# A new table of slots in a two-block image kernel on one core

### Which function is being tuned?

```python
def _L0_conv_ref(x, Wc, bc, Wkk, bkk, Wck, bck, b_ad, Wf, bf):
    f = relu(einsum('oc,nchw->nohw', Wc, x) + bc)                # 128 -> 32 channels
    gk1 = relu(mean(x, axis=(2, 3)) @ Wc.T + bc)
    g_kern = (gk1[:, :, None] * Wkk + bkk).reshape(N, Cm, 3, 3)
    xm = x.reshape(N, C, 3, H // 3, 3, W // 3).max(axis=(3, 5))
    sk = relu(einsum('oc,nckl->nokl', Wc, xm) + bc)
    dynW = relu(einsum('oj,ncjkl->nockl', Wck, stack([g_kern, sk], 2)) + bck)
    y = conv3x3_per_image(f, dynW) + b_ad
    return einsum('oc,nchw->nohw', Wf, y) + bf                   # 32 -> 128 channels

def _L1_conv_ref(x, w_qkv, b_qkv, w_proj, b_proj):
    # 8x8 windows, 8 heads of 16; each window's 64 queries see the keys of its 3x3 windows
    q, k9, v9 = windows(x @ w_qkv.T + b_qkv)
    attn = softmax(where(vmask, (q * scale) @ k9.T, -1e9))
    return (attn @ v9) @ w_proj.T + b_proj

x = x + _L0_conv_ref(_gn(x), ...)
x = x + _L1_conv_ref(_gn(x), ...)
```

### What does the change do?

Only the numbers of the three tables change. `PLAN` gives the slots of the pieces, `MAX_AT` the number of maximum steps in each slot, `OUT_AT` the quarters of a step in which the products with v are issued. No instruction, shape, buffer or semaphore is added or taken away.

```diff
--- before.py
+++ after.py
@@ -150,60 +150,60 @@
 
 PLAN = {
     0: {
-        "NP": [0.6, 3, 3.7, 5, 5.5, 15.7],
-        "P2": [20.5, 25.1],
-        "XN0": [10.5, 10.9, 10.9],
-        "PN": [9.5],
-        "F": [11.1, 13.3, 15, 16.2, 21, 23.7],
-        "A": [10, 18.6],
-        "DYN": [24.5],
-        "COPY": [27.8],
-        "N0": [28.3, 28.7, 30.2, 43.1, 43.3, 46.3],
-        "Y": [27.5, 28.3],
-        "O": [29.9, 31.1, 32.2, 34.1, 38.8, 39, 41.7, 43.1],
-        "ST1": [32.5, 33.1, 39.3, 42.2, 44.1, 46.3],
-        "N1": [57.6, 58.4, 58.6, 62.8, 70.4, 72],
-        "GM1": [49],
-        "GV1": [53.8],
-        "XN1": [54.3, 61.9, 67],
-        "QK0": [59.7, 62.7, 65.2, 68.7, 71.3, 74.3],
-        "PLACE": [70.8],
-        "MT": [72.7],
+        "NP": [0.3, 1.6, 2, 7.4, 10.4, 10.7],
+        "P2": [23.6, 24.3],
+        "XN0": [9.4, 9.5, 9.7],
+        "PN": [12.7],
+        "F": [9.9, 11.2, 13.9, 14.4, 17.4, 20.7],
+        "A": [15.8, 19.3],
+        "DYN": [23.9],
+        "COPY": [27.2],
+        "N0": [26.5, 27.1, 27.5, 33.6, 34.5, 58.6],
+        "Y": [26.3, 27.6],
+        "O": [29.7, 32.2, 33.3, 34, 36.1, 38.7, 42.8, 43.6],
+        "ST1": [33.8, 34.1, 38.2, 40.1, 44.5, 47.1],
+        "N1": [60.2, 60.9, 63.9, 68.4, 71, 72],
+        "GM1": [49.8],
+        "GV1": [53.3],
+        "XN1": [56.4, 61.2, 65],
+        "QK0": [61.6, 63.4, 66.8, 68.3, 70.7, 74.5],
+        "PLACE": [70.2],
+        "MT": [72],
     },
     1: {
-        "NP": [2, 2.7, 6.2, 6.9, 9.5, 21.7],
-        "V": [1.1, 3.3, 5.5, 7.1, 20.6],
-        "N0": [26.6, 27.9, 32, 33.8, 37.8, 54.5],
-        "QK1": [27.5, 33, 39.6, 52.8, 55.9, 64.1],
-        "QM": [37.1, 44, 53, 59, 71.2, 73.9],
-        "P0": [57.8, 60.1],
-        "N1": [57.4, 58.8, 61.4, 61.4, 64.4, 65.9],
-        "ST0": [36.3, 43.1, 51, 71.4, 71.9, 72.5],
-        "PLACE": [69.2],
-        "P1": [67.8, 72],
-        "PM": [69.3, 79.3, 79.4],
-        "MT": [70.3],
-        "GM0": [77.6],
-        "GV0": [79.3],
+        "NP": [2.3, 4.8, 6.4, 16.7, 20.2, 25.8],
+        "V": [1.6, 3.9, 5.9, 7.5, 27.6],
+        "N0": [26.6, 28.1, 32, 37.2, 37.3, 39.9],
+        "QK1": [37.6, 40.3, 46.2, 54.1, 56.2, 59.3],
+        "QM": [44.2, 45.9, 52, 57.2, 65.2, 73.7],
+        "P0": [64.4, 67.3],
+        "N1": [60.9, 60.9, 66.8, 67.7, 68.4, 68.5],
+        "ST0": [44.6, 53.1, 70.6, 72.1, 72.7, 73.8],
+        "PLACE": [67.8],
+        "P1": [71.8, 73],
+        "PM": [50.6, 78.1, 79.6],
+        "MT": [69.4],
+        "GM0": [77.8],
+        "GV0": [79.7],
     },
 }
 MAX_AT = {
     0: [
-        0, 0, 0, 0, 0, 0, 0, 0, 0, 0, 0, 3, 2, 3, 2, 2, 3, 1, 2, 1,
-        1, 3, 2, 2, 2, 2, 2, 1, 3, 3, 2, 3, 2, 1, 1, 2, 0, 3, 2, 3,
-        3, 0, 0, 2, 0, 2, 1, 0, 1, 2, 0, 0, 1, 1, 2, 0, 1, 0, 1, 0,
-        0, 0, 1, 0, 2, 1, 0, 1, 0, 0, 3, 0, 0, 0, 0, 0, 0, 0, 0, 0,
+        0, 0, 0, 0, 0, 0, 0, 0, 0, 0, 0, 0, 0, 3, 3, 3, 1, 2, 2, 1,
+        2, 3, 1, 2, 3, 3, 0, 3, 3, 3, 2, 2, 3, 2, 3, 1, 2, 1, 2, 3,
+        0, 2, 0, 3, 0, 2, 0, 0, 2, 1, 0, 0, 2, 0, 2, 1, 0, 0, 1, 0,
+        0, 0, 3, 0, 0, 0, 0, 2, 1, 3, 0, 0, 0, 0, 0, 0, 0, 0, 0, 0,
     ],
     1: [
-        0, 0, 0, 0, 0, 0, 0, 3, 2, 2, 1, 1, 3, 0, 2, 2, 2, 1, 2, 2,
-        0, 2, 1, 1, 0, 1, 3, 0, 3, 0, 1, 2, 2, 2, 1, 3, 2, 0, 3, 0,
-        2, 3, 0, 1, 2, 0, 2, 0, 2, 0, 2, 2, 0, 3, 0, 1, 2, 0, 0, 3,
-        0, 0, 1, 1, 1, 3, 3, 0, 0, 0, 0, 0, 0, 0, 0, 0, 0, 0, 0, 0,
+        0, 0, 0, 0, 0, 0, 0, 0, 0, 3, 2, 1, 1, 1, 2, 1, 2, 0, 3, 1,
+        2, 1, 1, 2, 2, 0, 2, 0, 0, 3, 2, 1, 2, 2, 1, 2, 1, 2, 3, 0,
+        3, 1, 2, 1, 2, 0, 0, 3, 2, 0, 2, 1, 1, 1, 0, 1, 2, 2, 2, 1,
+        1, 2, 1, 2, 1, 3, 0, 1, 0, 0, 0, 0, 0, 0, 0, 0, 0, 0, 0, 0,
     ],
 }
 OUT_AT = {
-    0: [(1, 2), (1, 2), (0, 2, 3), (0, 2), (0, 1, 2), (0, 2), (2, 3), (2, 3), (1, 3), (2, 3), (1, 3), (0,), (0, 1), (0, 1), (1, 2), (1, 3), (3,), (2,), (3,), (0, 1)],
-    1: [(0,), (0, 2), (0, 2, 3), (0, 2), (1, 3), (1,), (1, 3), (0, 3), (0, 2, 3), (0, 2), (0, 2, 3), (1, 2), (0, 2), (0,), (1, 3), (1,), (0, 2, 3), (1, 3), (1, 3), (1,)],
+    0: [(1, 3), (0, 2), (0, 1), (0, 3), (1, 2, 3), (0, 1), (0, 3), (0, 2), (0, 2, 3), (0, 3), (3,), (3,), (0, 3), (0, 3), (2,), (1, 3), (2,), (3,), (1, 2, 3), (1, 2)],
+    1: [(2,), (0, 1), (1, 2, 3), (0, 2), (1, 3), (0, 1), (1, 3), (0, 2), (3,), (1, 2), (3,), (3,), (3,), (1, 2), (1, 2), (2, 3), (0, 2, 3), (3,), (0, 1, 2), (1, 2)],
 }
```

### What did one profiled run look like?

How to read it: one execution, slowest core, us unless ns; L and a number is a source line. 1 busy time by engine, 2 the same in 40 slices (tenths; PEclk the granted TensorE clock), 3 DMA queues, 4 the chain that set the end, 5 groups by cost and what they waited for, 6 DMA issues and landing times.

```text
span 4587.3 us, 237592 instructions
## 1 busy us (share of the span) xinstructions
PE 4155.4 (91%) x107416; PEld 2567.0 (56%) x107416; DVE 3785.7 (83%) x8391; ACT 3240.0 (71%) x6689; POOL 1161.5 (25%) x1484
## 2 busy tenths in 40 slices
PE   4899999999999999999999999999899999999988
PEld 1455555555555555555555555555555555555554
DVE  3788888988888888888888888888888888889874
ACT  1477777777777777777777677777677777677776
POOL 1222222222223222223222223222222222232220
PEclk9799999999999999999999999999999999999999
DMA  2244343343342443442443433442433443433431
GB/s 49 54 94 81 68 90 62 77 93 75 75 90 55 84 94 67 79 80 63 89 90 66 83 75 64 94 90 62 88 66 73 94 79 71 90 59 80 94 61 35
DMA packets 161251, 347.52 MB, mean 76 GB/s; under 512 B 44800, under 2 KB 94592, under 8 KB 156144
## 3 DMA queue, kind: packets, MB, share of 16 engines
q1 hardware_dynamic: 160240, 332.32, 36.5%
HBM read 38.85 MB, written 37.75 MB: 17 GB/s over the span
## 4 chain that ended last, share of the span: by engine, by line
PE 52%; DVE 18%; SPq 16%; ACT 5%; DMA 4%; issue 4%; POOL 0%; ACTq 0%; POOLq 0%; DVEq 0%
PE mxp L688 15%; PE misc L688 13%; PE score L688 12%; DVE max_pair L1121 8%; SPq L508 8%; PE acc_a L688 8%; SPq L509 8%; DMA k_rows<-split 4%; PE acc_b L688 4%; ACT probs L959 3%; DVE rest L1086 2%; DVE xn L1039 2%; DVE max_set L1121 1%; DVE max_side L1121 1%; DVE split L1089 1%
## 5 line engine op out<-in xcount | busy, mean ns | idle before, releaser
L959 ACT ACTIVATE probs<-score 128x512 f32<-128x512 f32 (+2 forms) x5120 | 2575.2, 533 | 634.9 <-PE score L688 555.4
L1121 DVE TENSOR_REDUCE max_pair<-mxp 128x1 f32<-128x384 f32 (+1 forms) x3840 | 1987.6, 572 | 355.2 <-PE mxp L688 346.2
L688 PE MATMUL score<-q_rows,k_rows 104*32 104x256 bf16 (+2 forms) x36864 | 1919.3, 271 | 163.6 <-ACT probs L959 115.1
L688 PE MATMUL mxp<-k_rows,q_rows 96*32 96x384 bf16 (+1 forms) x30720 | 1584.3, 286 | 129.6 <-DMA k_rows<-split 83.9
L688 PEld LDWEIGHTS score<-q_rows,k_rows 104*32 104x32 bf16 x36864 | 952.2, 96 | 941.2 <-ACT probs L959 525.7
L688 PEld LDWEIGHTS mxp<-k_rows,q_rows 96*32 96x32 bf16 x30720 | 798.3, 96 | 426.2 <-DVE max_pair L1121 152.1
L688 PE MATMUL acc_a<-probs,v_tok 128*17 128x256 f32 (+4 forms) x15360 | 998.9, 336 | 7.9 <-issue 5.5
L688 PEld LDWEIGHTS acc_a<-probs,v_tok 128*17 128x17 f32 x15360 | 424.2, 97 | 220.6 <-issue 98.5
L631 POOL TENSOR_TENSOR split<-rest,split 128x384 bf16<-128x384 f32 x384 | 358.1, 933 | 729.8 <-DVE split L1089 402.9
L688 PE MATMUL acc_b<-probs,v_tok 128*17 128x256 f32 (+2 forms) x8704 | 514.9, 297 | 3.3 <-issue 2.7
L618 POOL TENSOR_TENSOR rest<-rest,split 128x384 f32<-128x384 f32 x192 | 176.4, 919 | 1214.8 <-ACT rest L930 1214.8
(11 more groups left out here) (78 smaller groups left out, 2958.6 us busy)
## 6 DMA issues: line engine op xcount, KB each, us to landing
q_rows<-split SPq DMA_DIRECT2D x256, 216.0 KB, 4.2
k_rows<-split SPq DMA_DIRECT2D x256, 216.0 KB, 4.8
x_in<-in_x SPq DMA_DIRECT2D x32, 1152.0 KB, 7.7
q_rows<-split SPq DMA_DIRECT2D x256, 144.0 KB, 4.9
k_rows<-split SPq DMA_DIRECT2D x256, 144.0 KB, 4.1
out<-x_old SPq DMA_DIRECT2D x96, 384.0 KB, 2.5
v_tok<-v_tok SPq DMA_DIRECT2D x256, 102.0 KB, 5.0
q_rows<-split SPq DMA_DIRECT2D x256, 72.0 KB, 3.2
```

What stands on the lines that cost most here:

```text
L688: last = nc.tensor.matmul(o[part, :], lhsT[:, part], rhs, start=start, stop=stop, skip_group_check=True)
L959: nc.scalar.activation(probs[s % 2][:, j, 0:w], score[n % 2][:, 0:w], ACT.Exp).then_inc(s_ex, 1)
L1121: nc.vector.tensor_reduce(dst, src, AX.X, ALU.max, negate=True).then_inc(s_mr, 1)
```

### How fast was the old version?

| | |
|---|---|
| median of 3 runs | 4602.14 us |
| lowest, highest | 4587.92, 4614.15 us |
| the profiled execution | 4589.15 us, span 4587.3 us |
| mean granted TensorE clock | 0.984 |
| TensorE busy | 4155.4 us (91%) |
| VectorE busy | 3785.7 us (83%) |
| ScalarE busy | 3240.0 us (71%) |
| GpSimd busy | 1161.5 us (25%) |

### What was expected?

TensorE was taken as the bound, before a ScalarE and VectorE chain; 4.1 us (QK stall and clock) plus 1.0 (heads) less 2.2 (crowding) left 2.9 an image, some 90 in all: 4,512 us, between 4,440 and 4,600.

### What happened to the run time?

Run time went down by 0.74%.

| | before | after |
|---|---|---|
| median | 4597.47 us (6 runs) | 4563.74 us (6 runs) |
| lowest to highest | 4587.92 to 4614.15 | 4546.13 to 4576.84 |
| profiled execution, span | 4587.3 us | 4564.5 us |
| mean granted clock | 0.984 | 0.993 |

The ratio is 0.9926, with a 95% interval of 0.9901 to 0.9951: 34 us less, give or take 12. The forecast was 90 us less. The two mean clocks differ mostly ahead of the loop over 30 images: there the kernel before ran 68.3 us at half speed and the kernel after 6.8, and its loop began no earlier for it (at 304.6 us beside 303.0). Over all runs the medians of the granted clock are 0.983 (32 runs) and 0.988 (6 runs).

The account below looks back on a forecast made before the run.

Parts of the forecast that it names:

- faster at 0.76: Whole kernel: chance 0.76 that it ends faster by over 0.5%; within 0.5% 0.12, slower by over 0.5% 0.12.
- the clock term: Phase 1, 12 us behind the first QK piece: clock at 0.75 gives up to 3.0 us, in 15 of 21 images.
- the QK stall: Phase 1, slot 27: TensorE idles 2.76 of 6 us for the last rows; moving the piece wins 2.76 us.
- the heads: Start of both phases: TensorE idles 1.95 and 1.31 us before the first maximum step; 1.0 of 3.3 us counted as won.
- the forecast 9: Phase 1: moving the first QK piece from slot 27 to 37 puts it about 9 us later.
- 2.2 us taken off for crowding: Steps that now stand closer together while VectorE is full: 2.2 us an image deducted, as an estimate.
- The forecast's strongest way to end slower: Stalls move on behind slot 37 and into VectorE waits: 2 us more an image, 4,665 us; slower by over 0.5% 0.12.

### Why the prediction had the direction right and the size wrong

The forecast was 4,512 us from 4,602, that is 90 less, with faster at 0.76; measured were 4563.74 beside 4597.47, 34 less. The direction and the first cause were right. What failed are sizes in the sum: the clock term above all, then the QK stall and the heads.

**What bounds the kernel, and where the change acts.** The forecast named three waits for row transfers: the head of either phase, and the first QK piece of phase 1 in slot 27, where ScalarE stands until the last of 24 transfers has landed. That the QK piece is the one that matters was right, and it is the main cause of the gain: with that piece alone moved from slot 27 to 31 the kernel took 0.9951 of its time, 22 us less (13 to 32; the medians lie 15 apart), and with it alone put back in the changed kernel 71 us more, for a stall twice as long as before (3.1 us on average, not 1.5). The last rows land 26.1 us into phase 1 on average, and slot 27 starts at 24.5; in 17 of 30 images ScalarE stood over 1 us there. The changed kernel has the piece in slot 37, which starts at 31.1 us, 6.7 us later and not the forecast 9, and still behind the rows.

**The QK stall at 2.76 us in 15 of 21 images, so 2.0 on average.** The step took its size from one image, whose stall was among the longest (ScalarE idle 2.95 us; the mean of the 30 is 1.51, the highest 3.6). The list of waits had the right sum, 30.1 us over 21 images, 1.4 each. (An image of the loop takes 138.6 us, not the 143 of the forecast, which changes little here.) With the piece moved alone, ScalarE still stood 0.6 us an image ahead of it for its product, so only 0.9 us went, and 0.8 us an image came through in the profiled execution, clock included (0.7 by the ratio of the runs, 0.5 by the medians).

**The clock, 3.0 us more in the same 15 of 21 images, so 2.1 on average: the step that failed most.** The image read had 6.8 us at the lower level, 1.2 GHz, right behind the stall, and the sum gave that to every image with a stall. All half-speed time of the loop was 68.3 us of before, in 17 stretches over 30 images, and it costs half of itself at most: 1.1 us an image. After the change it was 44.4 us, so 0.4 us an image was won at most between the two profiled executions, not 2.1. Only 11 of the 17 stretches begin in slots 26 to 33, where the QK stall is; 5 stand in slot 7 of phase 1, behind the head's wait for rows, to which the forecast gave no clock loss. The granted clock of all runs gives a wider bound: its median rose from 0.983 to 0.988, which is 23 us of the launch at most, 0.8 us an image. And with the first maximum steps alone put later, the half-speed time of the loop fell to 44.4 us as well, and the kernel was no faster. The Trainium skill prices such stretches the same way, throttled time times (1 - 1.2/2.4) (TensorE: Matmul & The Clock Gate, "HAM oscillation — how this bites in real kernels"), and names waits for transfers as their cause in its example. These runs agree in part: with longer stalls put back (3.1 us of TensorE idle in slots 25 to 29 on average) there were 22 such stretches and 109 us. With shorter ones they became fewer, but did not go. What share of the measured gain is clock stays open.

**The heads, 1.0 of 3.3 us.** Measured: nothing (0.9996 with the first maximum steps alone put two slots later). Most of the idle time there went (1.11 to 0.14 us an image in phase 0, 1.64 to 0.39 in phase 1), but VectorE was the next limit within ten slots, and the steps put off met it there: 1.65 us won in slots 10 to 14 of phase 0, 1.81 lost in slots 15 to 24.

**2.2 us taken off for crowding.** Of the right kind. The forecast had 5.1 us an image ahead of it, clock included. The traces show 3.8 us of idle time won at the three places, and 1.7 come back elsewhere, half of it in slots 35 to 44 of phase 1 (0.17 to 0.96). Taken off sizes that were too large, it could not save the sum.

**The forecast's strongest way to end slower,** stalls that move on instead of going, is what the heads did in full and the QK wait in part, but not enough for 4,665 us.

**What stays open.** The 12 us between the 22 that the QK piece won alone and the 34 of the whole change are not assigned, and the two intervals overlap (0.9930 to 0.9971, 0.9901 to 0.9951). By the medians it is 19 us beside 15. In the profiled executions an image took 137.84 us with the piece moved alone and 137.82 with all three tables, but the first of these ran 19 us under the median of its kernel. The 12 us can't be given to one table: each of the three was worth a loss when mixed with old ones (the new pieces alone +7.4%, the new maximum steps alone +4.7%, the old table of products with v in the changed kernel +2.1%, 4660.36 against 4563.74).

### What carries over to other kernels?

A stall costs what the list of waits sums up over many periods, not what one period shows; the clock loss behind it is to be counted over the whole span as well, from the granted clock, before it gets a term of its own. Putting work later to avoid a wait pays only if the engine that takes it up has room in the slots it moves to: read that engine's busy time there, not at the wait. Slot tables of engines that feed each other are one object: here a whole table mixed with those of the other layout cost three to ten times what the three together won.

### What did the runs show of the hardware that was not expected?

A second wait stood behind the first. In the changed kernel 10 gaps of TensorE over 2 us are left in the loop, and 9 of them begin 29.1 to 30.3 us into phase 1. One of them in the timeline (start, us, what, idle before and its releaser):

```profile
2333.93 0.40 PE L688 MATMUL score<-q_rows,k_rows 104*32 104x256 bf16 x8
...
2337.16 0.51 PE L688 MATMUL mxp<-k_rows,q_rows 96*32 96x192 bf16 x8 [2.83 <-issue]
...
2337.72 1.07 DVE L1121 TENSOR_REDUCE max_set<-mxp 128x2 f32<-128x384 f32 x2 [2.85 <-PE mxp L688]
...
2338.15 0.60 ACT L959 ACTIVATE probs<-score 128x512 f32<-128x512 f32 x1 [3.12 <-PE score L688]
```

TensorE stood 2.83 us with nothing that the profile shows to wait for, and VectorE and ScalarE stood behind it. In each of the nine, a packet of the instruction queue landed 0.8 to 1.5 us into the gap and TensorE went on 1.2 to 1.6 us later (here 2335.87, then 2337.16). The DMA engines from 2325 to 2345 us, by queue and for one issue:

```profile
q1 hardware_dynamic: 2069, 2.78, 57.6%
q8 instruction: 4, 0.07, 1.3%
...
x_in<-in_x SPq DMA_DIRECT2D x1, 1152.0 KB, 6.7
```

The load of the next image (1152 KB, issued at 2329.0, 6.7 us to landing) lies right before and in that time. That instructions come late behind it fits; no run moved this load, so it is not shown. Other kernels bear on it. With the first QK piece alone put back to slot 27 of the changed kernel, the load is issued at the same place (23.6 us into the phase, 23.8 in the changed kernel), and no gap over 2 us is left between 28 and 32 us. The kernel before has one such gap, the kernel before with its first maximum steps put later three, and with its first QK piece in slot 31 four, at 29.2 to 30.0 us. So the load alone does not make the gap: there is none behind the longest stall, and most where that stall is gone.

These gaps are where the clock fell in the changed kernel: 10 of its 12 half-speed stretches begin in slots 33 to 39 of phase 1, and each of the nine gaps has one of them behind it. Before, 5 of 17 begin in slot 7 and 11 of 17 in slots 26 to 33. Ahead of every one of these 29 stretches TensorE had stood idle for 1.6 to 3.4 us at a time, from a point 1.7 to 4.3 us earlier. Not every such gap brought one: of the gaps over 2 us, 12 of 16 did before and 9 of 10 after.
